# Both layers' projections first, and the two scans as one unrolled loop with layer 0's last shared batch, routing, scatter and experts beside layer 1's scan

## The chip, the cores and the metric

One core of one Trainium2 chip runs the whole program. Its engines are PE (matrix products, with PEld for its weight loads), DVE (vector), ACT (activations), POOL (a second vector engine, which here also issues the indirect DMAs) and SP, which only issues DMAs and waits. Each engine runs its own queue in order; semaphores tie the queues together. The metric is the device time in microseconds of one execution, as the median of several.

## What is computed

Two layers, each a selective-scan mixer and a mixture of experts, on four sequences (batches) of 512 tokens by 512 channels. The mixers of both layers take their input from `ctx_1024`, not from `x`; only their gate `z` comes from `x`. The reference, cut:

```python
x = x + xattn0(ctx_1024, _layernorm(x), ...)   # mixer of layer 0
x = x + ffn0(_layernorm(x), ...)               # 8 experts top-1, and a shared network
x = x + xattn1(ctx_1024, _layernorm(x), ...)   # mixer of layer 1
x = x + ffn1(_layernorm(x), ...)               # 8 experts top-2, and a shared network
# a mixer: project ctx, convolve, u = silu; x_proj gives dt_lo, B, C; delta = softplus(dt_proj(dt_lo))
#   for every token: state = state * exp(delta * A) + (delta * u) * B;  y = sum over 16 states of state * C
#   y = (y + D * u) * silu(z)
# ffn0: idx = argmax(logits); xs = x * sigmoid(max logit); out = expert[idx](xs) + shared(x)
```

## The kernel before

Channels lie on the 128 partitions: a batch has 4 groups `j` of 128 channels, a row of 512 elements is the sequence. Line numbers are those of the profile.

`stage_proj(k)` (L208) projects layer k: per group PE products (L255), ACT copies and first taps (L308), DVE taps (L343), ACT tanh (L299), DVE `u` into `Y` (L337), then `x_proj`; the B and C rows go to `bc_d` in DRAM, the dt rows stay in `xds`. It also fills the routing buffer `xs_d[k]` with zeros by one DMA from 128 partitions of a zeroed tile. The loads of all weights count on one semaphore, `w_in`.

`scan_stage(k, side, pair)` (L362) runs 4 batches x 4 groups x 16 states, one step each. In a step ACT makes `exp(delta * A)` into a PSUM bank (L503), POOL makes dBu = du * B (L542, two buffers), DVE scans over the sequence (L595), and multiplies the result of the step before by C into a slot `hC` (L571). PE adds the 16 hC of a group into one PSUM bank with products by the identity (L438); a hC slot is free when PE has summed it. With `pair`, 4 of the 16 adds of a group are made beforehand by POOL (L551), so PE does 12. Between the groups stand the softplus of the next group (ACT `prep`, seven instructions; POOL L513, L517, L521; DVE `copy_predicated`, the pick, L557) and its `dt_proj` on PE (L425). In the last group of a batch SP loads the next batch's B and C, broadcast to 128 partitions, in 8 DMAs of 1 MB. `in_batches` (L81) writes batches 0 and 3 out and loops over 1 and 2.

Beside each scan an object `side` places one layer's network into the steps: `side.step(engine, ..., b, n)` is called at step n = 16 j + i of batch b. `Shared` (L834 on) serves layer 0: while batch b is scanned, it applies the gate to its outputs, and for batch b - 1 adds the residual, norms it, and runs router logits and shared network in 64 pieces over steps 15 to 63; its results go to `sh_d`. So batch 3's shared work comes after the scan, as a tail. Then `stage_proj(1, scatter_parts())` has in front of the second projection the routing (`route_parts`, L654: chains on DVE, L712 to L785, with POOL, PE and ACT) and the scatter (`scatter_parts`: DVE scales 16 tiles of rows, POOL issues 16 indirect DMAs, L808, into `xs_d[0]`). `Experts(0)` stands beside the second scan: 24 tiles of 128 rows, each 14 pieces in a pipeline three tiles deep, 84 pieces to the 64 steps of a batch. A tile is 12 PE products of 128 x 512, two blocks of four transposes (L1203, L1211), and elementwise work on ACT and DVE (L1276, L1281), with 3 MB of weights loaded per tile. `stage_ffn1` (layer 1's network) and a combine follow; between stages stand barriers.

The order of all this in a step is that of the code, for instance on PE:

```python
if i >= y_at + 2:
    for v in range(sums):
        if when(v) == i:
            add_up(b, j, v)
side.step("pe", pe, b, j * NS + i)
```

Of the kernel before, what the change touches and what calls it, by code (L numbers as in the profile page):

```python
# [35 lines left out]
E = 8  # L36
# [67 lines left out]
def program(nc, x, ctxT, mix, moe0, moe1, out):  # L104
    ctx = ExitStack()
    with ctx:
# [29 lines left out]
        winT = W[:, 0:DC * D].rearrange("p (c e) -> p c e", c=DC)  # L136
        xprT = W[:, 1024:1024 + NJ * 48].rearrange("p (j r) -> p j r", j=NJ)
# [7 lines left out]
        cw = sb("cw", [P, NJ, NTAP])  # L145
        cbias = sb("cbias", [P, NJ])
        dtb = sb("dtb", [P, NJ])
        dsk = sb("dsk", [P, NJ])
        An = sb("An", [P, NJ, NS])
# [21 lines left out]
        zero = wk(19)  # L171
# [8 lines left out]
        xn_d = dram("xn_d", [T, P, D])  # L180
        moes = [Moe(0), Moe(1)]
# [26 lines left out]
        def stage_proj(k, first=None):  # L208

            first_pool, first_pe, first_act, first_dve = first or [lambda eng: None] * 4  # L210
            m = mix[k]
            n = f"p{k}_"
            w_in, ctx_in = sem(n + "weights_in"), sem(n + "ctx_in")
            xp_done, xpad_done, conv_done = sem(n + "xp_done"), sem(n + "xpad_done"), sem(n + "conv_done")
            th_done, u_done, xd_done, xds_done = sem(n + "th_done"), sem(n + "u_done"), sem(n + "xd_done"), sem(n + "xds_done")
            bc_out, chain, expa, pad0 = sem(n + "bc_out"), sem(n + "chain"), sem(n + "exp_a"), sem(n + "pad0")
            stat_done, mean_done, rstd_done = sem(n + "stat"), sem(n + "mean"), sem(n + "rstd")
            zeroed, zero_set, tap_done = sem(n + "zeroed"), sem(n + "zero_set"), sem(n + "first_tap_done")
            XP, XD = bank[0:4], bank[4]
            with nc.Block() as block:  # L220
                @block.sync
                def _(sp):
                    sp.dma_start(winT, m["in_proj"].rearrange("(c p) e -> p c e", p=P)).then_inc(w_in, 16)
                    sp.dma_start(cx, ctxT.rearrange("b (c p) l -> p b c l", p=P)).then_inc(ctx_in, 16)
                    sp.dma_start(xprT, m["x_proj"].rearrange("(j p) r -> p j r", p=P)).then_inc(w_in, 16)
                    sp.wait_ge(pad0, 4)
                    sp.dma_start(dtwT[0:NR, :], m["dt_proj"]).then_inc(w_in, 16)
                    sp.dma_start(cw[:, :, :], m["conv_w"].rearrange("(j p) w -> p j w", p=P)).then_inc(w_in, 16)
                    sp.dma_start(An[:, :, :], m["A_log"].rearrange("(j p) n -> p j n", p=P)).then_inc(w_in, 16)
                    for t_sb, t_d in ((cbias, "conv_b"), (dtb, "dt_b"), (dsk, "D")):  # L230
                        sp.dma_start(t_sb[:, :], m[t_d]).then_inc(w_in, 16)
                    if k == 0:
                        sp.dma_start(X[:, :, :], x.rearrange("(t p) d -> p t d", p=P)).then_inc(x_in, 16)

                    sp.wait_ge(zero_set, 1)
                    sp.dma_start(xs_d[k].rearrange("(t p) d -> p t d", p=P),
                                 zero.unsqueeze(1).broadcast_to([P, moes[k].tiles, D])).then_inc(zeroed, 16)
                    def batch(b):
                        sp.wait_ge(xds_done, b + 1)
                        sp.dma_start(bc_d[b + k * B], xds[NR:NR + 2 * NS, b, :]).then_inc(bc_out, 16)  # L240
                    in_batches(sp, batch)
                    sp.wait_ge(bc_out, 16 * B)
                    sp.wait_ge(zeroed, 16)

                @block.tensor
                def _(pe):
                    first_pe(pe)
                    pe.wait_ge(w_in, 128)
                    pe.wait_ge(ctx_in, 16)

                    def in_proj(b, j):
                        if not (isinstance(b, int) and b == 0):
                            pe.wait_ge(xpad_done, b * NJ + (j - 3))
                        for c in range(DC):
                            last = nc.tensor.matmul(XP[j][:, :], winT[:, c, j * P:(j + 1) * P], cx[:, b, c, :],  # L255
                                                    start=c == 0, stop=c == DC - 1)
                        last.then_inc(xp_done, 1)

                    def x_proj(b, j):
                        if j == 0:  # L260
                            at_least(pe, xds_done, b)
                        pe.wait_ge(u_done, b * NJ + j + 1)
                        nc.tensor.matmul(XD[0:48, :], xprT[:, j, :], Y[:, b * NJ + j, :], start=j == 0,
# [4 lines left out]

                    def batch(b):
                        for j in range(NJ):  # L270
                            if not (isinstance(b, int) and b == B - 1):
                                in_proj(b + 1, j)
                            x_proj(b, j)
                    in_batches(pe, batch)

                @block.gpsimd
                def _(pool):
                    nc.gpsimd.memset(dtwT[:, :], 0.0).then_inc(pad0, 1)
                    nc.gpsimd.memset(xds[:, :, :], 0.0).then_inc(pad0, 1)
                    nc.gpsimd.memset(zero, 0.0).then_inc(zero_set, 1)  # L280
# [1448 lines left out]
```

## Time and profile before

| | before |
|---|---|
| median of 3 runs | 2442.55 us (2440.7 to 2442.7) |
| the profiled execution | 2439.49 us |
| its span | 2437.7 us |
| mean granted clock of PE | 0.906 |
| busy, share of the span | PE 79%, DVE 58%, ACT 35%, POOL 42% |

The span runs from the first to the last instruction of the profiled execution; 1.8 us of that execution lie around it. The shares are averages over stages that differ: for a change in the scans the windows of those stages are to be read.

### The profile page before, as it was taken

How to read it: one execution, taken by the hardware profiler on the slowest of the kernel's cores; microseconds unless marked ns; L12 is line 12 of the kernel's file. 1: busy time of each engine (PE TensorE's matmuls, PEld its weight loads, DVE VectorE, ACT ScalarE, POOL GpSimd, SP SyncE). 2: the span in 40 equal slices, each digit the busy share in tenths (PEclk: the TensorE clock that was granted, in tenths of full speed). 3: DMA queues.
4: the chain of work that ended last, by engine and by line, in shares of the span. 5: the costliest groups of instructions: out<-in, count | busy, mean ns of one | idle time of the engine just before them, and what ended most of it. 6: DMA issues, size and time to landing. Idle time of an engine off the chain costs nothing. (4 is left out here: it accounts for less than half of the span.)

```text
span 2437.7 us, 20344 instructions
## 1 busy us (share of the span) xinstructions
PE 1937.3 (79%) x5075; PEld 881.3 (36%) x5075; DVE 1419.1 (58%) x1979; ACT 854.9 (35%) x1376; POOL 1013.9 (42%) x909
## 2 busy tenths in 40 slices
PE   7366787886887548888888881899599999999990
PEld 2012333332343113333333331544255555555540
DVE  5699887888972649999899983564211111011113
ACT  4455454554521345665566540111011111111110
POOL 0377665666740218888788871110500000000005
PEclk9588997998988769999999996899899999999995
DMA  6403012022001644564747435221654555455536
GB/s 220 192 0 138 1 42 113 0 78 78 5 13 62 239 184 155 217 245 160 280 161 301 158 122 215 64 74 43 214 188 157 168 184 182 149 177 180 174 128 211
DMA packets 100625, 345.92 MB, mean 142 GB/s; under 512 B 14960, under 2 KB 14960, under 8 KB 83120
## 3 DMA queue, kind: packets, MB, share of 16 engines
q1 hardware_dynamic: 92848, 319.65, 37.0%
q0 software_dynamic: 7680, 25.17, 3.1%
q8 instruction: 37, 0.61, 0.1%
q14 instruction: 60, 0.49, 0.1%
HBM read 286.06 MB, written 58.72 MB: 141 GB/s over the span
## 5 line engine op out<-in xcount | busy, mean ns | idle before, releaser
L542 POOL TENSOR_TENSOR work<-work,big 128x512 f32<-128x512 f32 x512 | 659.8, 1297 | 194.2 <-DVE bank L595 188.3
L595 DVE TENSOR_TENSOR_SCAN bank<-bank,work 128x512 f32<-128x512 f32 x512 | 625.0, 1221 | 116.4 <-ACT bank L503 56.8
L438 PE MATMUL bank<-work,ident 128*128 128x512 f32 x896 | 506.2, 675 | 211.4 <-DVE work L571 182.4
L503 ACT ACTIVATE bank<-work,An 128x512 f32<-128x512 f32 x512 | 349.4, 690 | 377.4 <-DVE work L571 374.1
L571 DVE TENSOR_TENSOR work<-bank,big 128x512 f32<-128x512 f32 x512 | 344.4, 673 | 4.2 <-PE bank L438 4.2
L438 PEld LDWEIGHTS bank<-work,ident 128*128 128x128 f32 x896 | 162.4, 205 | 503.5 <-DVE work L571 358.8
L1644 POOL DMA_INDIRECT W<-ys_d,slot x32 | 32.3, 1010 | 642.4 <-PEq L1631 633.0
L1601 PE MATMUL bank<-Y,big 128*128 128x512 f32 x528 | 262.6, 594 | 0.0
L1276 DVE SCALAR_TENSOR_TENSOR work<-work,bank 128x352 f32<-128x352 f32 (+1 forms) x63 | 36.5, 580 | 321.9 <-ACT work L1266 321.9
L1019 PE MATMUL bank<-W,work 128*128 128x512 f32 x384 | 193.7, 617 | 2.1 <-ACT work L1095 1.2
L1615 PE MATMUL bank<-big,W 128*128 128x512 f32 x352 | 170.8, 600 | 0.0
L1254 ACT COPY work<-bank 128x512 f32<-128x512 f32 x63 | 36.8, 584 | 307.6 <-PE bank L1239 307.6
L1601 PEld LDWEIGHTS bank<-Y,big 128*128 128x128 f32 x528 | 98.3, 191 | 77.0 <-issue 48.4
L1239 PE MATMUL bank<-work 128*128 128x512 f32 (+1 forms) x234 | 115.8, 605 | 5.2 <-DMA work<-down_last 5.2
L1228 PE MATMUL bank<-work 128*128 128x352 f32 x312 | 111.5, 459 | 0.0
L1019 PEld LDWEIGHTS bank<-W,work 128*128 128x128 f32 x384 | 74.3, 199 | 87.9 <-issue 86.3
L1281 DVE SCALAR_TENSOR_TENSOR work<-work,bank 128x352 f32<-128x352 f32 (+1 forms) x63 | 36.5, 580 | 119.2 <-PE bank L1228 119.2
L1218 PE MATMUL bank<-work 128*128 128x352 f32 x312 | 105.1, 459 | 0.9 <-DMA work<-gate 0.9
L551 POOL TENSOR_TENSOR work<-work 128x512 f32<-128x512 f32 x64 | 81.3, 1270 | 53.5 <-DVE work L571 53.5
L1552 ACT ACTIVATE work<-bank 128x512 f32<-128x512 f32 x44 | 26.2, 596 | 218.2 <-PE bank L1601 218.2
L255 PE MATMUL bank<-big,W 128*128 (+1 forms) x128 | 66.2, 653 | 42.7 <-DMA dsk<-D 42.7
L1218 PE MATMUL bank<-W,work 128*128 128x512 f32 x192 | 92.0, 609 | 2.1 <-DMA W<-gate 2.1
(206 smaller groups left out, 2303.1 us busy)
## 6 DMA issues: line engine op xcount, KB each, us to landing
big<-bc_d SPq DMA_DIRECT2D x64, 1024.0 KB, 6.8
work<-gate SPq DMA_DIRECT2D x39, 704.0 KB, 4.1
work<-up SPq DMA_DIRECT2D x39, 704.0 KB, 4.1
W<-gate SPq DMA_DIRECT2D x24, 1024.0 KB, 4.8
W<-up SPq DMA_DIRECT2D x24, 1024.0 KB, 4.7
W<-down SPq DMA_DIRECT2D x24, 1024.0 KB, 5.3
work<-down SPq DMA_DIRECT2D x39, 512.0 KB, 3.6
work<-xs_d SPq DMA_DIRECT2D x63, 256.0 KB, 4.4
```

The lines of the kernel that those rows point to most:

```text
L438: nc.tensor.matmul(YS[:, :], ident[:, :], hC[ring[u[0]]], start=v == 0, stop=v == sums - 1).then_inc(sum_done, 1)
L503: nc.scalar.activation(H[i % 4][:, :], delta[j % 2], ACT.Exp, scale=An[:, j, i:i + 1]).then_inc(dA_done, 1)
L542: nc.gpsimd.tensor_tensor(dBu[i % 2], du[j % 2], Bb[:, i, :], ALU.mult).then_inc(dBu_done, 1)
L551: nc.gpsimd.tensor_tensor(hC[ring[i - 3]], hC[ring[i - 3]], hC[ring[i - 2]], ALU.add).then_inc(pool_added, 1)
L571: nc.vector.tensor_tensor(hC[ring[i]], H[i % 4][:, :], Cb[:, i, :], ALU.mult).then_inc(hC_done, 1)
L595: nc.vector.tensor_tensor_scan(H[i % 4][:, :], H[i % 4][:, :], dBu[i % 2], 0.0, ALU.mult, ALU.add).then_inc(scan_done, 1)
L1019: ins = nc.tensor.matmul(dst[:, :], at[:, c * P:(c + 1) * P], w[:, c, :], start=c == 0, stop=c == DK - 1)
L1218: ins = nc.tensor.matmul(self.G[:, 0:self.F], self.xT[q][:, c * P:(c + 1) * P], self.wg[:, c, :], start=c == 0, stop=c == DK - 1)
L1228: ins = nc.tensor.matmul(self.U[:, 0:self.F], self.xT[q][:, c * P:(c + 1) * P], self.wu[:, c, :], start=c == 0, stop=c == DK - 1)
L1239: ins = nc.tensor.matmul(self.TB[:, :], self.hT[0:fn, c * P:(c + 1) * P], self.wd[0:fn, c, :], start=c == 0, stop=c == len(self.chunks) - 1)
L1601: ins = nc.tensor.matmul(dst[:, :], sgu[:, c, u // DK * FS + f * P:u // DK * FS + (f + 1) * P], xTb[b][:, c, :], start=c == 0, stop=c == D ...
L1615: ins = nc.tensor.matmul(down_bank(b, r)[:, :], hT[c][:, r * P:(r + 1) * P], sdw[:, c, :], start=c == 0, stop=c == NF - 1)
```

## The change

The main sequence becomes

```diff
-        stage_proj(0)
+        stage_proj()
         clear_semaphores()
-        scan_stage(0, Shared(moe0), pair=False)
-        clear_semaphores()
-        stage_proj(1, scatter_parts())
-        scan_stage(1, Experts(0, moe0), pair=True)
+        scan_stage(Beside(moe0))
```

`stage_proj()` projects the four batches of layer 1, then the four of layer 0, in one pipeline. Layer 1's `u` goes to DRAM (`u1_d`) and its dt rows too (`dt1_d`). Loads are reordered, and each waits on a semaphore of its own kind; the weights of both layers have their own room.

```diff
+            ORDER = [(1, b) for b in range(B)] + [(0, b) for b in range(B)]
...
+                    in_proj(1)
+                    ctx(0)
+                    conv(1)
+                    conv(0)
+                    for b in range(1, B):
+                        ctx(b)
+                    in_proj(0)
...
+                    for n, (k, b) in enumerate(ORDER):
+                        if k == 1:
+                            sp.wait_ge(u_done, (n + 1) * NJ)
+                            sp.dma_start(u1_d[b], Y[:, b * NJ:(b + 1) * NJ, :]).then_inc(u_out[b], 16)
```

`scan_stage(side)` writes out all 32 groups (8 batches `vb`, of which 4 to 7 are layer 1's); groups from 20 on use paired adds, those before single ones. The zero fills of `xs_d` now read 64 partitions of `xds`, in step 20 of batches 0 and 1:

```diff
+                def zeros(k):
+                    src = xds[P // 2:P, 0, :].unsqueeze(1).broadcast_to([P // 2, 2 * moes[k].tiles, D])
+                    sp.dma_start(xs_d[k].rearrange("(t p) d -> p t d", p=P // 2), src).then_inc(zeroed, 16)
+                def u1(b):
+                    side.past(sp, "v_done", (b + 1) * NJ)
+                    sp.dma_start(Y[:, b * NJ:(b + 1) * NJ, :], u1_d[b]).then_inc(u1_in[b], 16)
...
+                    if vb < 2 and n == 20:
+                        sp.wait_ge(hC_done, g * NS + i)
+                        zeros(vb)
+                    if g == 13 and i == 0:
+                        for b in range(2):
+                            u1(b)
+                    if g == 14 and i == 8:
+                        sp.wait_ge(dt_done, NJ * B)
+                        sp.dma_start(dtwT[0:NR, :], mix[1]["dt_proj"]).then_inc(dt1_in, 16)
+                        sp.dma_start(xds[0:NR, :, :], dt1_d.rearrange("b r l -> r b l")).then_inc(dt1_in, 16)
+                    if (vb, n) == side.ROOM_BACK:
+                        side.room_back(sp)
+                        for b in range(2, B):
+                            u1(b)
```

`Shared` spreads the last batch's 64 pieces over steps 15 to 50 of batch 4. The new `Beside` adds the rest to it: routing in nine places from (4,51) to (5,0), in room that two batches of `Y` leave; the scatter in steps 1 to 18 of batch 5, with the rows now scaled on ACT and one indirect DMA a step on POOL; and the experts from step 25 of batch 5, two pieces a step, with what is left after the last step.

```diff
+                span = (self.END if last else NJ * NS) - self.START
...
+        class Beside(Shared):
+            PAIRS = 5 * NJ
+            ROUTE = {"pool": ((4, 51),), "dve": ((4, 52), (4, 54), (4, 57), (4, 58), (4, 60), (4, 62), (5, 0)),
+                     "pe": ((4, 55),), "act": ((4, 55),)}
+            SCATTER, READY, ROOM_BACK = (5, 1), (5, 20), (5, 23)
+            FIRST = {"sp": (5, 20), "pe": (5, 25), "act": (5, 25), "dve": (5, 25)}
+            RATE = 2
...
+            def scatter(self, name, eng, t):
+                if name == "act" and 0 <= t < T:
+                    if t == 0:
+                        eng.wait_ge(self.routed, 1)
+                    if t >= 8:
+                        eng.wait_ge(self.out_done[t % 8], 16)
+                    nc.scalar.activation(self.rows[t % 8], X[:, t, :], ACT.Identity, bias=nbz[:, t, 0:1],
+                                         scale=rstdx[:, t, 0:1]).then_inc(self.row_done, 1)
+                if name == "pool" and 0 <= t - 2 < T:
...
+                    eng.wait_ge(self.row_done, t + 1)
+                    nc.gpsimd.indirect_dma_start(
+                        out=xs_d[0][:, :], out_offset=bass.IndirectOffsetOnAxis(ap=slot[:, 0, t:t + 1].bitcast(U32), axis=0),
+                        in_=self.rows[t % 8], in_offset=None).then_inc(self.out_done[t % 8], 16)
...
+                k = b * NJ * NS + n - (self.FIRST["pe"][0] * NJ * NS + self.FIRST["pe"][1])
+                if k >= 0:
+                    for p in range(k * self.RATE, (k + 1) * self.RATE):
+                        if p < (self.ex.N + 2) * self.ex.PIECES:
+                            self.ex.one(name, eng, *divmod(p, self.ex.PIECES))
```

How the order of instructions moves, at three places. On PE, within a group of layer 1's scan that has expert steps beside it, before (L438 is an add of hC, L425 dt_proj, L1203 and L1211 transposes, L1218, L1228 and L1239 the expert's products):

```order
L438 MATMUL bank<-work,ident 128x512 x3
L1218 MATMUL bank<-W,work 128x512 x4
L1203 MATMUL bank<-ident,work 128x128 x4
L1228 MATMUL bank<-W,work 128x512
L438 MATMUL bank<-work,ident 128x512 x3
L1228 MATMUL bank<-W,work 128x512 x3
L425 MATMUL bank<-xds,dtwT 128x512
L1239 MATMUL bank<-W,work 128x512 x2
```

and in the changed kernel (L474 is the add, L1122 and L1130 the transposes, L1137, L1147 and L1158 the products):

```order
L474 MATMUL bank<-work,ident 128x512 x3
L1147 MATMUL bank<-W,work 128x512 x2
L1158 MATMUL bank<-W,work 128x512 x4
L1130 MATMUL bank<-ident,work 128x128 x4
L1137 MATMUL bank<-W,work 128x512
L474 MATMUL bank<-work,ident 128x512 x3
L1137 MATMUL bank<-W,work 128x512 x3
L1122 MATMUL bank<-ident,work 128x128 x4
L1147 MATMUL bank<-W,work 128x512 x4
```

Between two runs of three adds stood five expert products and stand now seven.

On DVE, the routing before, at the head of the second projection and between two stages (its first row is the last router logit of the shared tail):

```order
L989 COPY lg<-bank 128x8
L611 UNCONDITIONAL_BRANCH
L318 UNCONDITIONAL_BRANCH
L712 CAST work<-work 128x128
L713 CAST work<-work 128x192
L714 COPY work<-lg 128x128
```

and now, in batch 4 (L608 is the scan, L592 the product by C):

```order
L608 SCALAR_TENSOR_TENSOR bank<-bank,work 128x512
L592 TENSOR_TENSOR work<-bank,big 128x512
L723 CAST Y<-Y 128x128
L724 CAST Y<-Y 128x192
L725 COPY Y<-lg 128x128
L729 TENSOR_REDUCE Y<-Y 128x16
L730 TENSOR_TENSOR Y<-Y 128x128
L731 TENSOR_TENSOR Y<-Y 128x128
L732 TENSOR_REDUCE Y<-Y 128x16
L733 TENSOR_TENSOR Y<-Y 128x128
L608 SCALAR_TENSOR_TENSOR bank<-bank,work 128x512
```

The chain is cut into pieces, each behind one step's scan and product.

On POOL, the scatter before:

```order
L693 AFFINE_SELECT work<-work 128x128
L695 IOTA work 128x192
L808 DMA xs_d<-work,slot 3072x512 x16
L220 UNCONDITIONAL_BRANCH
L615 UNCONDITIONAL_BRANCH
```

and now (L561 is dBu, L571 a paired add):

```order
L571 TENSOR_TENSOR work<-work 128x512
L1256 DMA xs_d<-Y,slot 3072x512
L561 TENSOR_TENSOR work<-work,big 128x512
L1256 DMA xs_d<-Y,slot 3072x512
L561 TENSOR_TENSOR work<-work,big 128x512
L1256 DMA xs_d<-Y,slot 3072x512
```

The sixteen DMAs that stood in a row now stand one behind each dBu.

## Rows read from the trace of the kernel before

**Rows 1.** Windows: stretch, us, busy by engine (instructions), PE's clock, DMA share, GB/s.

```profile
103.30:232.70 129.40, 86.91 (x130) 25.83 (x130) 121.07 (x138) 72.42 (x104) 100.57 (x80) 0.80 0.25 94
232.70:395.20 162.50, 128.41 (x315) 55.38 (x314) 136.79 (x169) 82.09 (x124) 106.80 (x93) 0.93 0.16 59
395.30:559.60 164.30, 131.84 (x312) 56.45 (x312) 137.51 (x168) 82.53 (x125) 105.71 (x92) 0.88 0.16 58
559.60:674.50 114.90, 88.15 (x225) 37.60 (x226) 104.72 (x129) 61.73 (x92) 79.58 (x72) 0.94 0.06 23
780.00:906.90 126.90, 56.98 (x107) 17.75 (x108) 66.39 (x145) 41.62 (x66) 25.39 (x28) 0.67 0.59 223
1016.00:1058.00 42.00, 37.34 (x96) 15.97 (x95) 40.04 (x47) 27.79 (x43) 35.41 (x29) 1.00 0.95 369
1043.20:1147.10 103.90, 88.68 (x226) 37.52 (x225) 94.79 (x110) 62.40 (x95) 87.32 (x70) 1.00 0.53 188
1760.00:2360.00 600.00, 599.10 (x1782) 313.21 (x1782) 82.59 (x141) 92.67 (x217) 0.00 (x0) 1.00 0.52 172
```

**Rows 2.** Windows of the scans on DVE alone, to the end of each layer.

```profile
559.60:712.00 152.40, 78.09 (x64) 0.94 0.06 21
1323.80:1458.50 134.70, 78.15 (x64) 1.00 0.47 168
```

**Rows 3.** Timeline of DVE, first projection: start, us, instruction, idle before, releaser.

```profile
13.64 0.17 DVE L326 TENSOR_SCALAR cw<-cw 128x16 f32<-128x16 f32 x1 [11.63 <-DMA dsk<-D]
...
19.10 2.99 DVE L343 SCALAR_TENSOR_TENSOR W<-W,cw 128x512 f32<-128x512 f32 x4 [4.86 <-ACT W L308]
...
70.80 0.69 DVE L337 SCALAR_TENSOR_TENSOR Y<-W 128x512 f32<-128x512 f32 x1 [0.70 <-ACT W L299]
...
98.39 0.73 DVE L557 COPY_PREDICATED work<-work 128x512 f32<-128x512 uint32 x1 [14.15 <-POOL work L513]
103.32 1.23 DVE L595 TENSOR_TENSOR_SCAN bank<-bank,work 128x512 f32<-128x512 f32 x1 [4.20 <-POOL work L542]
```

**Rows 4.** Timeline of the routing's first and last step on DVE, and of the scatter.

```profile
783.28 0.23 DVE L712 CAST work<-work 128x128 f32<-128x128 int32 x1 [16.02 <-POOL work L695]
...
798.07 0.17 DVE L785 TENSOR_TENSOR rstdx<-rstd,wgt 128x16 f32<-128x16 f32 x1
...
804.77 0.96 POOL L808 DMA_INDIRECT xs_d<-work,slot  x1 [0.30 <-issue]
```

**Rows 5.** Timeline of PE in layer 1's scan (two records make one product).

```profile
1054.81 0.60 PE L1203 MATMUL bank<-ident,work 128*128 128x128 f32 x4
1055.24 3.60 PE L1228 MATMUL bank<-W,work 128*128 128x512 f32 x8
1058.68 1.88 PE L438 MATMUL bank<-work,ident 128*128 128x512 f32 x4
```

**Rows 6.** Window 1043.2 to 1147.1: PE's longest wait, then DVE by line.

```profile
PE bank L438 <- DVE work L571: 12.2, 9, 1.8
...
L595 DVE TENSOR_TENSOR_SCAN bank<-bank,work 128x512 f32<-128x512 f32 x48 | 58.7, 1223 | 8.5 <-POOL work L542 5.1 <-ACT bank L503 3.3
L557 DVE COPY_PREDICATED work<-work 128x512 f32<-128x512 uint32 x3 | 4.6, 1541 | 0.0
L1276 DVE SCALAR_TENSOR_TENSOR work<-work,bank 128x512 f32<-128x512 f32 x4 | 2.7, 675 | 0.0
```

**Rows 7.** Timeline, end of batch 1 of layer 0, ACT and DVE.

```profile
366.58 0.60 ACT L1100 ACTIVATE work<-bank 128x512 f32<-128x512 f32 x1 [3.16 <-DMA sh_d<-work]
367.21 0.69 DVE L983 SCALAR_TENSOR_TENSOR work<-work,bank 128x512 f32<-128x512 f32 x1 [5.83 <-ACT work L1100]
...
382.44 1.23 DVE L595 TENSOR_TENSOR_SCAN bank<-bank,work 128x512 f32<-128x512 f32 x1 [2.64 <-ACT bank L503]
...
395.29 1.23 DVE L595 TENSOR_TENSOR_SCAN bank<-bank,work 128x512 f32<-128x512 f32 x1 [5.89 <-ACT bank L503]
```

**Rows 8.** DMA issues: tensors, queue, kind, KB each, us from issue to landing.

```profile
xs_d<-work SPq DMA_DIRECT2D x1, 9984.0 KB, 31.7
```

More of the change, by code:

```diff
@@ L267, in _ @@
                         in_proj(0, j)
-                    def batch(b):
+                    for n in range(2 * B):
                         for j in range(NJ):
[L271 to L274, printed above, removed]
+                            if n < 2 * B - 1:
+                                in_proj(n + 1, j)
+                            x_proj(n, j)
                 @block.gpsimd
@@ L315, in _ @@
-                    in_batches(act, batch)
-                    copy_xd(B - 1)
+                                tanh(n, j - 1)
+                            if j == 1 and n:
+                                copy_xd(n - 1)
+                        tanh(n, NJ - 1)
+                        if n == B:
+                            for i in range(2):
+                                act.wait_ge(late_in[i], (64, 48)[i])
+                                nc.scalar.activation(An[i][:, :, :], An[i][:, :, :], ACT.Exp).then_inc(expa, 1)
@@ new lines, in ring, with unit, when, steps @@
+            def ring(s):
+                i = s % NS
+                return i % 4 if paired(s // NS) else i % 3 if i < NS - 1 else 1
+            def unit(s):
+                for v, u in enumerate(units[s // NS]):
+                    if s % NS in u:
+                        return v, u
+            def when(g, v):
+                u = units[g][v]
+                return max(u[-1] + (3 if len(u) == 2 else 1), when(g, v - 1) if v else y_at[g] + 2)
+            def steps():
+                for g in range(GROUPS):
+                    for i in range(NS):
+                        yield g, i, g // NJ, g % NJ * NS + i
@@ L462, in tensor @@
-                in_batches(pe, batch)
-                for v in range(sums):
-                    if when(v) >= NS:
-                        add_up(B - 1, NJ - 1, v)
+                for g, i, vb, n in steps():
+                    if g:
+                        for v in range(len(units[g - 1])):
+                            if when(g - 1, v) == NS + i:
+                                add_up(g - 1, v)
+                    if i == y_at[g] + 1 and g < GROUPS - 1:
+                        at_least(pe, y_done, g)
+                        pe.wait_ge(pre_read, g + 1)
+                        dt_proj(g + 1)
+                    if i >= y_at[g] + 2:
+                        for v in range(len(units[g])):
+                            if when(g, v) == i:
+                                add_up(g, v)
+                    side.step("pe", pe, vb, n)
@@ L466, in tensor, with prep @@
+                for v in range(len(units[-1])):
+                    if when(GROUPS - 1, v) >= NS:
+                        add_up(GROUPS - 1, v)
                 side.after("pe", pe)
             def scalar(act):
-                def prep(b, j, step):
-                    g = b * NJ + j
+                def prep(g, step):
+                    j, k = g % NJ, g // NJ // B
                     if step == 0:
@@ L508, in scalar @@
-                in_batches(act, batch)
+                for g, i, vb, n in steps():
+                    s = g * NS + i
+                    if i == 0:
+                        act.wait_ge(delta_done, g + 1)
+                    at_least(act, hC_done, s - 3)
+                    nc.scalar.activation(H[i % 4][:, :], delta[g % 2], ACT.Exp,
+                                         scale=An[vb // B][:, g % NJ, i:i + 1]).then_inc(dA_done, 1)
+                    if y_at[g] + 3 <= i <= y_at[g] + 5 and g < GROUPS - 1:
+                        prep(g + 1, i - y_at[g] - 3)
+                    side.step("act", act, vb, n)
```

616 lines of the change are left out of this document (273 added, 343 removed).

## The prediction

> **What bounds the kernel now.** I read the windows by stage first, then the timeline where two stages meet, then the grouped lines and waits of a steady stretch of each scan. In the windows the reader is to see DVE at 91 to 94% busy wherever a scan runs [rows 1], 64 scans to a batch [rows 2]: a scan step is paced by DVE, 2.02 us bare (129.4 us for 64), 2.39 us beside layer 0's shared network (114.9 us for 48), 2.16 us beside the experts (103.9 us for 48). Between the last scan of layer 0 (712.0) and the first of layer 1 (906.9) no scan runs for 194.9 us: shared tail, routing, scatter, second projection, softplus, the longer of its two windows with DVE at 52% [rows 1]. From 1760 on PE is 100% busy at full clock; that last network is not touched, so all the change can do is move the end of the scans, 1458.5 [rows 2].
>
> **What goes, and what it costs to put elsewhere.** I rebuild the time of the last scan piece by piece.
>
> *Projection.* Layer 0's four batches take 19.1 to 71.5, 52.4 us, and the first scan starts at 103.3 [rows 3]. Four more batches of the same instructions add 52.4. DVE's first work waits for the landing of the last of the small weights, at 13.6 [rows 3]; the new order needs only six small loads behind 1 MB instead of 2.5 MB, and I take 6 us off (0 to 8). The u of layer 1 goes out and back by DMA, 8 MB in all, at times when the queue is otherwise light; at 300 GB/s or more [rows 1], the window from 1016, no wait needs it. First scan at 103.3 + 52.4 - 6 = 149.7.
>
> *Layer 0's scan.* Batch 0: 129.4, batches 1 and 2: 162.5 and 164.3, as now [rows 1]. Batch 3 now ends without the next batch's loads; in one loop it becomes a batch like 1 and 2, 163.4, with the jam at their end: an sh_d tile queues behind 2 MB of B and C, ACT cannot reuse its buffer, DVE stands 5.8 us, and 5.9 again at the next batch's start [rows 7]. Sum 149.7 + 129.4 + 326.8 + 163.4 = 769.3.
>
> *The zero fill* of both routing buffers leaves the projections for steps 20 of batches 0 and 1. Hidden if done before SP's next urgent DMA. 9984 KB took 31.7 us [rows 8]; the first sh_d tile of batch 1 is issued 20 steps (48 us) later, so nothing. The fill now reads 64 partitions, where it read 128. The Trainium skill, "SBUF — State Buffer", section on Door 1 (the DMA port swizzle), says that partitions 64 to 127 reach only 8 of 16 ports and that a span of 64 moves no more than one of 32, about 200 GB/s; by it the fill would take some 50 us, an estimate, and the sum would hardly change; no run here shows it. Without the page: a doubling to 63.4 us is my upper bound, and prices a rival below.
>
> *Batch 4* is layer 1's first, single adds, with layer 0's last shared batch in steps 15 to 50 instead of 15 to 63. Steps 0 to 14 as in batch 3: 15 x 2.39 = 36. The 36 dense steps: bare 36 x 2.02 = 72.7; shared work costs a batch 162.5 - 129.4 = 33.1, less the 8.5 us of jam at its end that loads do not cause here (5.8 and 2.6 us of waits in that group) leaves 24.6, of which I put 21 here: 94. PE: 36 adds and two or three dt products at 0.86 us and 4 tiles of 12 products and three transpose blocks, some 83 us [rows 5], still under that. Then 13 steps of 2.02 = 26.3 and the routing chain on DVE, 783.3 to 798.2 = 15.0 us [rows 4], no longer hidden nor exposed but simply added to DVE's queue; its round trips to PE, ACT and POOL lie behind the steps between its pieces. Its price beside POOL is not in the trace; the nearest row is the predicated copy, 0.73 us alone, 1.54 us beside POOL's adds [rows 3, 6]. POOL has at most two products to run before it waits for a scan, so each of the seven pieces can lose 0 to 2.5 us: 0 to 17, I take 5. Batch 4: 36 + 94 + 26.3 + 15 + 5 = 176.3, to 945.6.
>
> *Scatter.* Row scaling moves to ACT, which idles. 16 indirect DMAs at 0.96 + 0.30 us [rows 4] come onto POOL, one a step, behind whose queue stand the dBu products that every scan waits for. POOL's own work is 87.3/3 = 29.1 us a group [rows 1], so these 16 steps take 29.1 + 16 x 1.26 = 49.3 instead of 34.6. With 9 steps of 2.16: 68.8, to 1014.4. Experts' first loads follow in the five steps left for them.
>
> *Experts.* 364 pieces at 2 a step instead of 84 in 64 steps: a tile passes in 7 steps, not 10.7, so a group of 16 steps carries 2.29 tiles instead of 1.5. This is where I expect the pace to change hands. Four products take 3.43 us at full clock, a block of four transposes 0.43 [rows 5]: 12 products and 2 blocks are 11.2 us a tile. The three groups from 1043.2 hold 88.7 us of PE work in 103.9 [rows 1]; 2.36 more tiles make it 88.7 + 26.4 = 115.1, 38.4 a group. DVE in the same three: 94.8 busy + 8.5 waiting [rows 1, 6], plus 2.36 x 2 x 0.6 = 2.8, is 35.6 a group. So PE ends last, by 2.8 us a group. Some waits stay with it: for Y before dt_proj, and where DVE's heavy steps (the pick, the wait for ACT's exponentials) starve its adds, because a hC slot frees only when PE has summed it. I add 0.9: 39.3. The ends are 35.6 (DVE paces) and 103.9/3 + 26.4/3 = 43.4 (PE's present waits all stay). 167 steps are left, 10.44 groups: 410.3, to 1424.7.
>
> *DMA.* A boundary of batches already saturates the queues: 369 GB/s, share 0.95 over 42 us [rows 1], at no visible cost. With the denser experts a last group moves 8.4 MB of B and C and 2.29 x 3.67 MB, 16.8 MB, 43 us at 0.39 MB/us against 39.3: 4 us at each of two boundaries, part of it covered by loads issued five steps ahead; 6 in all (0 to 16). Two more products after the last scan and the start of the first tile: 3.
>
> *Sum.* 1424.7 + 6 + 3 = 1433.7 against 1458.5: -24.8. From the profiled execution's 2439.5 that is 2414.7; the median of the runs lies 3.1 above it, so **2418**.
>
> **Rivals.**
> *DVE keeps the pace* (chance 0.15). For it: PE has 13 us of waits on hC in three groups [rows 6] and engines that run in order can close them. Then 10.44 x 35.6 = 371.7, 38.6 less: 2379. Against: 38.4 of PE work does not fit into 35.6.
> *PE's waits stay* (0.19), the slower end. In place: the experts' steps on PE. DVE's hC, ACT's tanh and copies, and the transposes now follow one another two steps apart instead of three, and seven ACT instructions of each group belong to the softplus; if PE loses at these points what it waits now, a group takes 43.4: +42.8, 2460. It decides from 39.3 + 24.8/10.44 = 41.7 us a group: above that the change is a loss. Against: the waits of now are those of an engine that is ahead of DVE; one that is behind finds its operands ready. In the last network PE runs at 100% at full clock [rows 1], so density itself does not slow it.
> *The zero fill holds the shared outputs* (0.08). At 63.4 us it ends after ACT's wait for the first sh_d tile, 22.6 steps or 54 us on: 9 us more, 2427. The page named above makes this likelier than the rows do, but smaller.
> That the change does not do what it says: the order of instructions shows routing, scatter and shared work inside the scan's queue, and 334 of 364 expert pieces before its end, so I give it nothing of its own.
>
> **How the numbers follow.** Forecast 0.58, 2400 to 2437 by the ends of start (0 to 8), routing (0 to 17), boundaries (0 to 16) and a group of 38.4 to 40.5. 0.2% of 2442.5 is 4.9 us, about what a measurement of this kernel can tell from no change. Faster by more: 0.58 + 0.15 + 0.08 = 0.81; of the slower rival's 0.19, 0.06 falls within 0.2% (41.2 to 42.2 us a group) and 0.13 above. The range leaves about half of each outer rival: 2378 to 2452.
>
> **What would show it.** First scan near 150; batch 4 near 176 us; POOL without gaps in the 16 scatter steps, 49 us; in the expert steps PE over 95% busy at clock 1.00 and DVE waiting for PE's sums, groups of 38 to 41 us; the last scan near 1430; the last network as long as before. I am wrong if DVE is still without waits on PE there, if PE shows its old gaps, if the clock falls below 1.00 in these steps, or if the scan stalls on SP's loads.

## The result, and the profile after

| | before | changed |
|---|---|---|
| median of the runs | 2441.76 us | 2396.55 us (2396.33 to 2404.08) |
| the profiled execution, its span | 2439.49, 2437.7 | 2404.08, 2402.1 |
| last scan ends (profiled) | 1458.5 | 1411.3 |
| from there to the end of the span | 979.2 | 990.8 |

The ratio is 0.9822, with a 95% interval of 0.9803 to 0.9842: 45 us are gained, where 24.5 were forecast. (Before, four runs are in this median; the 2442.55 of the table ahead is that of three.) The median lies 3.5 us under the band of 2400 to 2437 that the prediction gave to its forecast, and inside its whole range of 2378 to 2452. The profiled execution is the slowest of the four; the other three lie within 0.4 us of each other, 7.6 below it. What follows is read from that profiled execution.

The windows of the changed kernel by batch, then the scatter's group and nine groups beside the experts (columns as in [rows 1]):

```profile
150.60:278.90 128.30, 87.33 (x130) 26.24 (x130) 120.66 (x137) 72.42 (x104) 100.16 (x80) 0.79 0.47 142
278.90:441.80 162.90, 129.85 (x315) 56.33 (x314) 135.91 (x169) 81.87 (x124) 105.93 (x93) 0.91 0.45 123
441.80:605.60 163.80, 129.62 (x312) 56.28 (x312) 135.90 (x168) 82.39 (x125) 105.02 (x92) 0.90 0.16 58
605.60:769.10 163.50, 128.96 (x312) 56.11 (x312) 135.91 (x169) 82.43 (x125) 105.02 (x92) 0.91 0.19 72
769.10:944.10 175.00, 130.94 (x314) 55.47 (x314) 148.59 (x217) 79.17 (x120) 100.16 (x94) 0.88 0.15 56
944.10:993.80 49.70, 22.86 (x27) 7.48 (x28) 34.16 (x44) 29.46 (x42) 42.09 (x36) 0.64 0.29 111
1030.40:1375.70 345.30, 332.87 (x884) 152.85 (x883) 294.25 (x347) 192.84 (x305) 262.25 (x208) 0.99 0.73 267
```

In the last row PE is busy 96% of the time (in [rows 1], the window from 1043, 85%), which points to PE as what now ends last beside the experts. These are groups 22 to 30 of the 32 groups, counted from 0; nine groups in 345.3 us are 38.4 a group. PE's and DVE's waits in the same window (who, for whom; total us, times, longest):

```profile
PE bank L474 <- DVE work L592: 11.6, 5, 3.3
```

```profile
DVE bank L608 <- ACT bank L528: 36.2, 24, 4.4
DVE work L592 <- PE bank L474: 4.8, 8, 1.2
...
DVE bank L608 <- POOL work L561: 3.5, 10, 0.6
```

DVE does wait, but the rows name ACT's exponentials (L528), not PE's sums. The timeline of ACT in group 23, one of the slowest with 41.0 us, shows why; under it DVE's wait that ends there:

```profile
1081.79 0.58 ACT L1173 COPY work<-bank 128x512 f32<-128x512 f32 x1 [3.62 <-PE bank L1158]
1082.27 0.70 ACT L528 ACTIVATE bank<-work,An 128x512 f32<-128x512 f32 x1
1082.98 1.28 ACT L514 ACT_TABLE_LOAD   x1
...
1087.23 1.28 ACT L528 ACT_TABLE_LOAD   x1
1088.53 1.30 ACT L528 ACTIVATE bank<-work,An 128x512 f32<-128x512 f32 x2
```

```profile
1089.25 1.23 DVE L608 TENSOR_TENSOR_SCAN bank<-bank,work 128x512 f32<-128x512 f32 x1 [4.44 <-ACT bank L528]
```

ACT's copy of an expert's output waits 3.6 us for PE's products, the exponentials queue behind it, then the softplus between two table loads puts 5.5 us more in front of the next one (1082.98 to 1088.53). So two readings are open: PE has more work than a group's time, and ACT only hands its lateness on; or ACT's queue is what costs. The runs below separate them.

Behind the scan, PE's timeline of the changed kernel, then the same place before:

```profile
1418.01 0.60 PE L1130 MATMUL bank<-ident,work 128*128 128x128 f32 x4
1423.86 6.13 PE L1158 MATMUL bank<-W,work 128*128 128x512 f32 x8 [5.24 <-DMA W<-down]
```

```profile
1465.17 3.67 PE L1239 MATMUL bank<-W,work 128*128 128x512 f32 x8 [2.54 <-DMA W<-down]
```

The last tile's down weights are loaded where the tile before is still being read, so PE stands 5.2 us, and the eight records that follow take 6.1 us instead of 3.7. The window of these records shows a granted clock of 0.57, close to the lower of PE's two levels (1.2 of 2.4 GHz); over the eight records of before it was 1.00:

```profile
1423.86:1429.60 5.74, 5.74 (x8) 2.35 (x8) 0.00 (x0) 0.00 (x0) 0.00 (x0) 0.57 0.00 0
```

From the end of the last scan to the first gather of the next stage (POOL's first indirect DMA there) it is now 23.5 us (1434.8 - 1411.3), 15.1 before (1473.6 - 1458.5).

### The profile page after: what moved, and what is told of

It is laid out like the page before. It is cut to its first block and busy times, and to the rows that moved or that the text cites. A ratio compares the mean times of both kernels' runs of the same rounds, so it can differ in the third digit from the quotient of the medians.

```text
span 2402.1 us, 18775 instructions
## 1 busy us (share of the span) xinstructions
PE 1959.0 (82%) x5107; PEld 901.3 (38%) x5107; DVE 1415.0 (59%) x1962; ACT 855.9 (36%) x1392; POOL 989.3 (41%) x889
## 5 line engine op out<-in xcount | busy, mean ns | idle before, releaser
L561 POOL TENSOR_TENSOR work<-work,big 128x512 f32<-128x512 f32 x512 | 658.5, 1291 | 265.7 <-DVE bank L608 263.9
L474 PE MATMUL bank<-work,ident 128*128 128x512 f32 x928 | 536.9, 693 | 226.5 <-DVE work L592 175.9
L608 DVE TENSOR_TENSOR_SCAN bank<-bank,work 128x512 f32<-128x512 f32 x512 | 624.9, 1221 | 137.5 <-ACT bank L528 88.9
L528 ACT ACTIVATE bank<-work,An 128x512 f32<-128x512 f32 x512 | 345.9, 691 | 256.2 <-DVE work L592 253.1
L474 PEld LDWEIGHTS bank<-work,ident 128*128 128x128 f32 x928 | 179.5, 216 | 521.6 <-DVE work L592 333.7
L592 DVE TENSOR_TENSOR work<-bank,big 128x512 f32<-128x512 f32 x512 | 343.9, 672 | 9.1 <-PE bank L474 8.8
L957 PE MATMUL bank<-W,work 128*128 128x512 f32 x384 | 198.6, 622 | 0.0
L1173 ACT COPY work<-bank 128x512 f32<-128x512 f32 x63 | 36.9, 585 | 396.9 <-PE bank L1158 396.9
L1158 PE MATMUL bank<-work 128*128 128x512 f32 (+1 forms) x234 | 115.8, 605 | 4.7 <-DMA work<-down_last 4.7
L1147 PE MATMUL bank<-work 128*128 128x352 f32 x312 | 111.5, 460 | 0.0
L1137 PE MATMUL bank<-work 128*128 128x352 f32 x312 | 106.6, 465 | 1.1 <-DMA work<-gate 1.1
L1158 PE MATMUL bank<-W,work 128*128 128x512 f32 x192 | 90.1, 608 | 5.6 <-DMA W<-down 5.4
L1147 PE MATMUL bank<-W,work 128*128 128x512 f32 x192 | 89.5, 604 | 0.0
L1137 PE MATMUL bank<-W,work 128*128 128x512 f32 x192 | 88.8, 593 | 0.7 <-ACT work L1166 0.7
```

Source lines behind the costliest of these rows:

```text
L474: nc.tensor.matmul(YS[:, :], ident[:, :], hC[ring(g * NS + u[0])], start=v == 0, stop=v == len(units[g]) - 1).then_inc(sum_done, 1)
L528: nc.scalar.activation(H[i % 4][:, :], delta[g % 2], ACT.Exp, scale=An[vb // B][:, g % NJ, i:i + 1]).then_inc(dA_done, 1)
L561: nc.gpsimd.tensor_tensor(dBu[i % 2], du[g % 2], Bb[:, i, :], ALU.mult).then_inc(dBu_done, 1)
L592: nc.vector.tensor_tensor(hC[ring(s)], H[i % 4][:, :], Cb[:, i, :], ALU.mult).then_inc(hC_done, 1)
L608: nc.vector.tensor_tensor_scan(H[i % 4][:, :], H[i % 4][:, :], dBu[i % 2], 0.0, ALU.mult, ALU.add).then_inc(scan_done, 1)
L957: ins = nc.tensor.matmul(dst[:, :], at[:, c * P:(c + 1) * P], w[:, c, :], start=c == 0, stop=c == DK - 1)
```

## The experiments

All are the changed kernel with an edit; all medians in microseconds, beside 2396.55 of the changed kernel. Executions of one kernel spread over 4 to 17 us, and an interval reaches 3 to 6 us to either side, so differences of medians under some 5 us are not told apart. Traces spread too. e1, e2, e3, e5 and e6 have the changed kernel's instructions up to group 19; their batches 1 to 3 take 478.0 to 489.1 us together, and the changed kernel's take 490.2, the most of the six. Groups 22 to 30 take 38.4 to 38.9 us in the five traces in which they are unaltered (changed kernel, e2, e4, e6, e7).

| run | median | ratio to before, interval | groups 22 to 30, mean us |
|---|---|---|---|
| changed kernel | 2396.55 | 0.9822 (0.9803 to 0.9842) | 38.4 |
| e1_pairs7 | 2402.03 | 0.9842 (0.9826 to 0.9858) | 38.5 |
| e2_single20 | 2392.08 | 0.9801 (0.9784 to 0.9817) | 38.7 |
| e3_rate84 | 2449.64 | 1.0032 (1.0018 to 1.0046) | 34.6 |
| e4_store_first | 2381.07 | 0.9741 (0.9722 to 0.9761) | 38.9 |
| e5_half_down | 2368.09 | 0.9711 (0.9687 to 0.9734) | 37.0 |
| e6_last_down | 2394.47 | 0.9800 (0.9783 to 0.9817) | 38.4 |
| e7_three | 2370.59 | 0.9696 (0.9675 to 0.9718) | 38.6 |
| e8_five_pairs | 2362.68 | 0.9668 (0.9650 to 0.9687) | 37.3 |
| e9_exp_ahead | 2373.28 | 0.9711 (0.9692 to 0.9730) | 37.6 |
| e10_five_ahead | 2340.79 | 0.9582 (0.9565 to 0.9599) | 36.8 |
| e11_six_pairs | 2359.62 | 0.9665 (0.9645 to 0.9685) | 37.7 |
| e12_half_ahead | 2353.29 | 0.9624 (0.9607 to 0.9642) | 36.0 |

**What the dense experts are worth.**

```diff
-                    for p in range(k * self.RATE, (k + 1) * self.RATE):
+                    for p in range(k * 84 // 64, (k + 1) * 84 // 64):
```

> Experts at 84 pieces to 64 steps, the density of the kernel before, instead of 128. Theory (at two pieces a step PE paces, below that DVE): groups fall from 38.1 to 34.7, the last scan ends near 1376, and the 145 pieces that are left, 10.4 tiles, pass behind it at 11.2 to 13 us each, 116 to 135 us where 23 were: total 2453 to 2475. Rival A (the waits on ACT's queue are there at any density, as each tile's pieces bring them): groups 36 to 37, total 2468 to 2495. Rival B (behind the scan the tiles are held by weight loads, 3.67 MB each at 390 MB/ms or 9.4 us, and by latency: more than 15 us each): total over 2490.

The groups fall to 34.6 us and the last scan ends at 1368.7, 43 us earlier, but the tiles that are left take from there to 1484.4 until the next stage gathers, 115.7 us. The window of groups 22 to 30, and one tile of PE's timeline behind the scan:

```profile
1026.00:1337.30 311.30, 265.49 (x659) 113.07 (x658) 285.81 (x334) 183.50 (x279) 261.04 (x208) 0.98 0.58 212
```

```profile
1387.88 0.60 PE L1130 MATMUL bank<-ident,work 128*128 128x128 f32 x4
1388.31 3.60 PE L1137 MATMUL bank<-W,work 128*128 128x512 f32 x8
1391.75 0.60 PE L1122 MATMUL bank<-ident,work 128*128 128x128 f32 x4
1392.18 3.60 PE L1147 MATMUL bank<-W,work 128*128 128x512 f32 x8
1395.62 3.60 PE L1158 MATMUL bank<-W,work 128*128 128x512 f32 x8
1399.05 0.60 PE L1130 MATMUL bank<-ident,work 128*128 128x128 f32 x4
```

From one L1130 to the next 11.17 us: a tile behind the scan costs PE's products and no more, so the theory held, with a total 3 us under its range, and both rivals fell. Inside the scan the 8.2 tiles that the step to two pieces adds (115 of 14 pieces) cost 43 us, 5.2 each. At the density of before, the whole change would be slower than the kernel before by 0.3% (0.2 to 0.5): with the rest of it in place, all of the gain hangs on this rate.

**What paces the groups beside the experts.** First, less work on PE and more on POOL:

```diff
-            mixed = [u for q in range(0, NS, 4) for u in ((q, q + 1), (q + 2,), (q + 3,))]
+            mixed = [(q, q + 1) for q in range(0, NS - 2, 2)] + [(NS - 2,), (NS - 1,)]
```

> Seven instead of four pairs of products by C are added on POOL in the groups from 20 on, so PE makes 9 adds a group, not 12. In the changed kernel a group beside the experts takes 38.1 us (1030.4 to 1411.3 is ten groups in 380.9), with PE busy 368.5 of it. Theory (PE ends last there): 3 adds at 0.857 us leave PE, 2.6 us a group, and DVE's 34 to 35.6 us come next: groups of 35.5 to 36, last scan 22 to 27 us earlier, total 2370 to 2375. Rival A (ACT's queue: DVE's 38.6 us of waits name ACT's exponentials, which stand behind copies that wait for a tile's products, a matter of latency, not of PE's sum of work): groups stay at 38, total 2394 to 2399. Rival B (POOL takes over: 28.6 us of its work a group and 3 more adds at 1.27 make 32.4, with its own waits for DVE between): groups 37 to 38.5, total 2388 to 2400.

Nothing gained, but not for rival A's reason. DVE's waits in groups 22 to 30:

```profile
DVE bank L608 <- POOL work L561: 26.4, 40, 1.5
DVE bank L608 <- ACT bank L528: 17.1, 10, 4.2
```

The waits on ACT halve (36.2 to 17.1) and those on POOL take their place (3.5 to 26.4): rival B. That said little on PE, so work was taken from PE alone:

```diff
-                if 10 <= m < 10 + len(self.chunks) and self.has(t, -1, N):
+                if 10 <= m < 10 + len(self.chunks) and self.has(t, -1, N) and not (self.k == 0 and m in (11, 12)):
```

> Two of the four down products of every expert tile of layer 0 are left out; nothing is changed on POOL, DVE or ACT. A group of 16 steps holds 2.29 tiles, so 3.9 us of PE work go from the changed kernel's 36.9 a group. Theory (PE's sum of work ends last): groups 22 to 30 fall from a mean of 38.4 to 35 to 36, DVE's pace, and DVE's waits on ACT's exponentials (36.2 us in those nine groups) fall below 15; last scan 25 to 35 us earlier, total 2360 to 2373. Rival A (latency: ACT's copies and exponentials in one queue): groups stay over 37.5, the waits over 25 us, total over 2385.

The total is in the theory's range, but not by PE alone: the last scan ends 29.1 us earlier, of which 16.1 are won from group 22 on and 12.2 in batches 1 to 3, where this run has the changed kernel's instructions, so these are spread. The group time is not the theory's: 37.0, between the two, with 23.4 us of waits on ACT. Then ACT's queue alone:

```diff
-                    at_least(act, hC_done, s - 3)
-                    nc.scalar.activation(H[i % 4][:, :], delta[g % 2], ACT.Exp, ...
+                    for x in ((0, 1) if s == 0 else (s + 1,)):
+                        if x < GROUPS * NS:
...
+                            at_least(act, hC_done, x - 3)
+                            nc.scalar.activation(H[ix % 4][:, :], delta[gx % 2], ACT.Exp, ...
```

> The changed kernel with one thing moved: ACT makes the exponential of a step one step earlier in its queue, ahead of the side work of the step before; no work is added or taken away on any engine. Theory (PE's sum of work ends last beside the experts; DVE's waits on ACT only hand PE's lateness on): groups 22 to 30 stay between 37.5 and 38.5 (mean 38.4 now), total within 4 us of 2396.5 but for what batch ends give. Rival A (ACT's queue: exponentials stand behind copies that wait for PE, and behind two table loads with the softplus): the 36.2 us of waits on ACT in these nine groups fall below 15, their mean to 36 to 37, and the 20 us of such waits in batch 4 and 6 in groups 8, 12 and 16 fall too: total 2345 to 2375.

23 us faster, in rival A's range, but beside the experts the mean falls by only 0.8 us, to 37.6, as the theory had it. DVE's waits in these nine groups have changed their name: those on ACT fall from 36.2 to 11.5, those on PE's sums rise from 4.8 to 10.3.

```profile
DVE bank L611 <- ACT bank L531: 11.5, 6, 3.9
DVE work L595 <- PE bank L474: 10.3, 14, 2.5
```

The rest of the gain comes from batch ends (41 us instead of 46 to 49 in groups 7, 11 and 15) and batch 4 (group 18: 38.8 instead of 43.9). There rival A was right: with nothing taken away, waits on ACT's queue cost about as much as the whole forecast gain. The order has a price as well: batch 0, which has no network beside it, takes 133.3 us instead of 128.3, and in e10 again; why was not followed. And the two together:

> Both the exponentials one step earlier in ACT's queue and two of four down products of every expert tile left out. Theory (beside the experts a group costs PE's sum of work, and ACT's queue adds what is left): with the exponentials ahead a group takes 37.6 at 36.8 us of PE work; at 34.0 us of PE work DVE paces, groups of 34.7 to 35.5, DVE's waits on ACT under 10 us in nine groups, total 2345 to 2355. Rival (neither alone: DVE meets PE, ACT and POOL at different steps, and a group keeps some 2 us of such waits however little PE has to do): groups of 36.3 to 37, total 2360 or more.

36.0, again between the two; the total, 2353.3, is in the theory's range. Windows of groups 22 to 30 of e5, e9 and e12, in this order:

```profile
1017.40:1350.00 332.60, 305.57 (x811) 137.06 (x810) 292.83 (x346) 194.08 (x308) 262.07 (x208) 0.99 0.76 278
```

```profile
1010.00:1348.30 338.30, 330.97 (x891) 152.53 (x890) 294.86 (x346) 197.52 (x309) 261.57 (x208) 1.00 0.75 273
```

```profile
1009.90:1334.00 324.10, 302.22 (x804) 137.00 (x803) 292.87 (x346) 197.23 (x306) 261.53 (x208) 0.99 0.78 285
```

With the exponentials ahead, PE is busy 98% and 36.8 of 37.6 us a group: there its sum of work sets the time. Of the changed kernel's 38.4 us, 37.0 are PE's work and 0.8 went with ACT's queue mended. Taking 3 us of PE's work a group away (37.0 to 34.0 in e5, 36.8 to 33.6 in e12) brings 1.4 us alone and 1.6 with the queue mended; it doesn't reach the 34.6 of e3. Of the 1.4 us a group between e12 and e3, 0.8 are DVE's own work for the more tiles (292.87 in e12, 285.81 in e3, over nine groups): at this density DVE's pace, by an estimate from these two rows, is 35.4. The other 0.6 are waits: in e12 they are spread over POOL, ACT and PE, and the groups range from 34.2 to 38.0 with the place of the tiles in them; what of that is which is left open.

**The scatter.**

```diff
-            PAIRS = 5 * NJ
+            PAIRS = 5 * NJ + 1
```

> Group 20, in which the scatter stands, uses single adds on PE; the paired ones begin with group 21. Theory (POOL's queue sets the pace of the scatter steps): four adds of 1.27 us leave POOL, the group falls from 49.7 to 44.6, total 2391. Rival (each step waits for the round trip from a row made on ACT to the indirect DMA that reads it): the group stays within 1 us of 49.7, total 2396.

The group takes 44.2 us, 5.5 less, as the theory had it; with seven pairs (e1) it took 53.4, 3.7 more for three pairs of 1.27. The window of group 20 in e2, to be held against 49.70 above:

```profile
934.00:978.20 44.20, 27.55 (x35) 8.22 (x36) 32.60 (x44) 29.22 (x42) 37.22 (x32) 0.70 0.32 125
```

POOL's queue sets these steps: a DMA and the dBu behind it stood back to back in the changed kernel, 2.5 us a step.

```profile
959.02 1.01 POOL L1256 DMA_INDIRECT xs_d<-Y,slot  x1 [0.17 <-ACT Y L1248]
960.06 1.27 POOL L561 TENSOR_TENSOR work<-work,big 128x512 f32<-128x512 f32 x1
961.50 1.01 POOL L1256 DMA_INDIRECT xs_d<-Y,slot  x1 [0.17 <-issue]
```

The median moved by 4.5 us, at the edge of what the spread lets one see; the group's row decides.

**The jam at a batch's end** (in both kernels; [rows 7]):

```diff
+                    if 1 <= vb <= 3:
+                        side.step("sp", sp, vb, n)
+                    at = (3, 7, 14, 15) if 1 <= vb <= 3 else (3, 7, 11, 15)
+                    if g % NJ == NJ - 1 and i in at and g < GROUPS - 1:
+                        c = at.index(i)
...
+                        chunk(vb + 1, c)
```

> In batches 1 to 3 SP issues a store to sh_d before the loads of the next batch's B and C that stand in the same step, and the third pair of those loads comes three steps later. Theory (the 7.0 us that DVE loses in groups 7, 11 and 15, and the 5.8 us in the groups behind 7, 11 and 15, are ACT's wait for a store queued behind 2 MB): each end of a batch gains 7 to 13 us, total 2358 to 2376. Rival (PE's work of these groups, or the wait for B and C moved, takes over): 1 to 4 us each, total 2385 to 2394.

The median falls by 15.5 us, to 2381.1, between the two ranges. Groups 7, 11 and 15 take 41.5 to 41.6 us; they took 47.1 to 48.5 in the changed kernel and 46.0 to 48.9 in the five other traces with the same instructions there. So a batch's end gains 4 to 7 us, less than the theory's 7 to 13. DVE's wait there in the changed kernel, and in e4:

```profile
415.02 0.69 DVE L919 SCALAR_TENSOR_TENSOR work<-work,bank 128x512 f32<-128x512 f32 x1 [7.01 <-ACT work L1038]
```

```profile
407.18 0.69 DVE L924 SCALAR_TENSOR_TENSOR work<-work,bank 128x512 f32<-128x512 f32 x1 [2.62 <-ACT work L1043]
```

The other half of the theory fell: the waits on ACT at the start of groups 8, 12 and 16 are 5.8 to 5.9 us in e4 and were 5.4 to 5.8. They are not this store; e9 takes them to 2.5.

**The tail.**

```diff
+                    if self.k == 0 and t == N:
+                        sp.wait_ge(self.dBu_done, (2 * B * NJ - 1) * NS + 4)
+                        self.load(sp, t - 1, Bb[:, 0:4, :], "down", "d_last")
```

> The down weights of the last expert tile are loaded into the first quarter of the B buffer, free after step 3 of the last group, instead of behind the products that read the tile before. Theory (behind the scan PE waits 5.2 us for that load, and its eight records then take 6.1 us, 3.7 in the kernel before): 5 to 8 us, total 2389 to 2392. Rival (the barrier waits for the stores of the results, 12.1 us from issue to the next stage, whatever PE does): 0 to 3 us, total 2394 to 2397.

From last scan to first gather 18.0 us instead of 23.5, and PE's wait is gone:

```profile
1418.25 0.60 PE L1134 MATMUL bank<-ident,work 128*128 128x128 f32 x4
1419.58 3.70 PE L1163 MATMUL bank<-big,work 128*128 128x512 f32 x8 [0.73 <-ACT work L1183]
```

The median, 2.1 lower, lies in the rival's range, but that is less than the spread: the trace shows the 5.5 us, the times alone would not.

**Together.** e7 is e2, e4 and e6; e8 adds the pair (2, 3) to the four, e11 the pairs (2, 3) and (6, 7) with (8, 9) in place; e10 is e8 and e9.

> Single adds in group 20, the stores to sh_d ahead of the loads, and the last down load early, together. Theory (three places, one behind the other on the same path): the sum of the three, -4.5, -15.5 and -6: total 2370. Rival (the first two share what they gain with the clock or with the experts' steps): 2378 or more.

2370.6, as forecast: the gains add up, within the spread (with e6's own 2.1 in place of 6 the sum would be 2374.5).

> As the three together, and five pairs a group on POOL instead of four, the fifth early in the group, away from the softplus that POOL makes in steps 9 to 14. Theory (PE ends last, POOL has 9 us of a group free): 0.86 us a group, ten groups, total 8 below the three together, 2362. Rival (POOL's pairs cost DVE in waits for dBu what PE gains, as with seven pairs): within 3 us of the three together.

7.9 us below e7, as expected for the total; the groups fall by more than PE's 0.86 us (38.6 to 37.3), and why by more was not followed.

> The four earlier gains together, with six pairs a group on POOL, none of them in the softplus steps 13 and 14 but one at 15. Theory (PE still ends last at 36 us of work with five pairs): 0.86 us a group less, total 2354 to 2358. Rival (POOL: with seven pairs DVE's waits for dBu rose from 3.5 to 26.4 us in nine groups): 2362 to 2370.

Between the two, and within the spread of e8; the groups are no shorter (37.7).

> The four earlier gains together (2362.7) and the exponentials one step earlier. Theory (PE's sum): PE has 36 us of work in a group, these groups take 37.3 with five pairs, so at most 1 us a group is left: 2353 to 2363. Rival A (ACT's queue): groups near DVE's 34.5 to 35.5, and the batch ends and batch 4 shorter: 2315 to 2345.

2340.8, in rival A's range, though the groups (36.8) are nearer to the theory's: what the queue brings lies at the batch ends and in batch 4. The ratio is 0.9582 of the kernel before (0.9565 to 0.9599), 56 us below the change itself. This version beats both kernels. Its groups 22 to 30:

```profile
991.00:1321.80 330.80, 323.50 (x873) 149.13 (x872) 295.00 (x346) 196.73 (x309) 272.40 (x217) 1.00 0.76 279
```

PE is busy 98% at full clock: in these groups 0.8 us a group is left beside its own work. What batch 0 lost by the new order, 5 us, is still open.

## Why the prediction came out as it did

Step by step, forecast and measured:

| step | forecast | measured |
|---|---|---|
| first scan | 149.7 | 150.6 |
| batch 0 | 129.4 | 128.3 |
| batches 1 and 2 | 326.8 | 326.7 |
| batch 3 | 163.4 | 163.5 |
| batch 4 with shared tail and routing | 176.3 | 175.0 |
| scatter and nine steps | 68.8 | 69.8 |
| experts to the last scan, loads and end | 419.3 | 397.4 |
| last scan ends | 1433.7 | 1411.3 |

Two readings and two sums of the working are off, and none carries the result. DVE's 91 to 94% does not hold for batches 1 and 2, where [rows 1] gives 84%: that is the jam. DVE's terms beside the experts add up to 106.1, 35.4 a group and not 35.6. PE's terms for the dense steps of batch 4 add up to 80 and not 83; its busy time there was 87.5 of 99.0. And the 3 us for the work behind the last scan stand in the 1433.7, so the last scan itself was forecast for 1430.7.

*Projection.* The rows that answer to [rows 3]:

```profile
8.14 0.17 DVE L338 TENSOR_SCALAR cw<-cw 128x16 f32<-128x16 f32 x1 [6.13 <-DMA W<-x_proj]
...
13.98 2.99 DVE L353 SCALAR_TENSOR_TENSOR W<-W,cw 128x512 f32<-128x512 f32 x4 [4.80 <-ACT W L318]
```

The shorter loads bring 5.1 us (19.1 to 14.0), forecast 6. The batches follow at 13.1 us each as before.

*Layer 0's scan.* Batches 1 to 3 took 490.2 us together, as forecast, and that close it was luck: the same instructions took 478.0 to 489.1 us in five other traces.

*Batch 4* came out right by two errors: the 36 dense steps took 99.0 (forecast 94), the 13 steps with the routing 40.5 (46.3). The routing's pieces lose almost nothing to POOL: 40.5 - 26.3 leaves 14.2 for the six of seven pieces in them, next to 15.0 for the whole chain in [rows 4].

*Zero fill.* The DMA issue's row (KB, us to landing):

```profile
xs_d<-xds SPq DMA_DIRECT2D x1, 9984.0 KB, 52.5
```

From 64 partitions 9984 KB took 52.5 us, 195 GB/s, where 128 took 31.7 [rows 8]. The Trainium skill, "SBUF — State Buffer", section on Door 1 (the DMA port swizzle), gave about 200 GB/s for such a span, from which I had estimated some 50 us: the trace agrees. My bound of 63.4, which the rival needed, was too high. Issued at 327.8, the fill landed at 380.3, beside the first store to sh_d (issued 374.1, 6.9 us); group 6 took 40.5 us with it and group 10, with none, 40.5.

*Experts.* This step failed in its size: 397.4 us for 419.3. Of the 21.9 us, 3 are the term for what follows the last scan, 6 the loads and 12.5 the pace of the groups. That PE ends last there was right (e9, e12), but a group takes 38.1 us to the last scan, not 39.3. PE's work was taken as 38.4 us a group, from the 88.7 us that three groups held [rows 1] plus the new tiles; it is 36.9 (368.5 us in the ten groups from 1030.4). By the working's own price of 0.857 a product and 11.2 a tile, the three groups before hold 39 products of adds and dt_proj and 4.5 tiles, 33.4 + 50.4 = 83.8 us: the busy time counts 5 us too much, since a record with nothing behind it is shown with 0.6 us and one in a stream with 0.43, and the old groups were full of gaps. The nine groups of e3, at the same density, show the same surplus: 265.5 us busy for 251.5 by count (117 products and 13.5 tiles), 1.6 a group. At 83.8 the forecast of PE's work would have been 36.7. Next, the loads of B and C were to cost 6 us at two boundaries and cost nothing that can be seen: group 23, which has them, took 41.0 us, and group 30, which has none but stands seven groups or 16 tiles later, at the same place of the experts' order, 41.1. And the 0.9 us of remaining waits came out as 1.2 (38.1 - 36.9).

*Behind the last scan* I gave 3 us for more products; up to the first gather it was 8.4, with a late load that the forecast did not see, and 3.2 more are lost further on in the next stage, which I have not followed. So of the 19.4 us by which the last scan ends before 1430.7, the profiled execution keeps 10.6 (2404.1 for 2414.7). The median lies 7.5 below this execution; that batches 1 to 3 took longest in its trace fits this, but no trace of a faster execution of this kernel shows it. The working had only the scan's queues in view, not that a shorter time per tile brings the last load closer to its use.

*What would show it*: I wrote that DVE would wait for PE's sums. It waits for ACT (36.2 us of some 50 in nine groups), whose queue holds the exponentials behind copies that wait for PE; the working had this queue only as a part of its 0.9 us of waits, and it hid PE's pace until e9 put the exponentials ahead. PE was over 95% busy as written. The clock was 0.99 there, a hundredth under the 1.00 that I had made a condition; a hundredth of PE's work is 0.4 us a group, an estimate. The rivals: DVE doesn't keep the pace, PE's old waits did not stay, the fill holds nothing. The clock fell to 0.64 in the scatter's group, where PE has little to do, and was back at 0.99 with the experts.

What the runs add is how much the step that carried the forecast is worth: without two pieces a step the change loses (e3). The second rival's own case, 43.4 us a group, did not come: the ten groups range from 35.5 to 41.1.

## What to carry to other kernels

Before filling an idle engine's time with side work, add up that work's own products at the price of a running stream; summed busy times of a stretch full of gaps overstate it. When two chains of work share one in-order queue, put the instruction that the pacing engine waits for ahead of those that wait for the side work: on ACT this was worth 23 us with no work removed, though the batch with no side work lost 5 by it. And look at the first load behind the seam as well as at the seam: a denser pipeline runs into its own buffer reuse at its end.

## What was not expected of the hardware

A wait of PE was dearer than itself. After 5.2 us of waiting behind the scan its next eight records took 6.13 us at a granted clock of 0.57; after 2.5 us (before) 3.67, and after 0.73 (e6) 3.70, both at 1.00. In e3 PE had run at 1.00 behind the scan (1456 to 1467.7), and there too 5.2 us of waiting were followed by a stretch at 0.54, near the lower level:

```profile
1472.92 6.73 PE L1158 MATMUL bank<-W,work 128*128 128x512 f32 x8 [5.24 <-DMA W<-down]
```

The two table loads around each softplus, 1.28 us each on ACT, need not hold up DVE: with the exponentials one step ahead DVE's waits on ACT in groups 22 to 30 fell from 36.2 to 11.5 us, with the same 18 table loads. How much of the 36.2 came from the loads and how much from the copies that wait for PE, no run separates.
